# Attention layer of a four-layer graph network: the order of every engine's instructions in a step, changed

**Profile.** How to read it: one execution, slowest core, us unless ns; L and a number is a source line. 1 busy time by engine, 2 the same in 40 slices (tenths; PEclk the granted TensorE clock), 3 DMA queues, 4 the chain that set the end, 5 groups by cost and what they waited for, 6 DMA issues and landing times. The chain is left out here.

```text
span 2389.6 us, 72533 instructions
## 1 busy us (share of the span) xinstructions
PE 2271.5 (95%) x26314; PEld 1789.3 (75%) x26314; DVE 2066.2 (86%) x4622; ACT 1525.9 (64%) x2700; POOL 1495.2 (63%) x1361
## 2 busy tenths in 40 slices
PE   7899999996999999999997989999999999999995
PEld 4677777775777777777774777777777777877774
DVE  5999999997777777777785899999999999999997
ACT  4566666664666666666664666666666666666664
POOL 2677777775534444444442567777778777777776
PEclk9999999998999999999998999999999999999998
DMA  2322222222211112111120222222222222222221
GB/s 76 98 78 71 84 76 72 81 70 72 65 61 53 55 62 63 55 57 55 63 63 29 86 65 84 72 76 78 70 83 78 73 85 77 71 84 72 76 78 54
DMA packets 150721, 168.33 MB, mean 70 GB/s; under 512 B 45670, under 2 KB 150640, under 8 KB 150640
## 3 DMA queue, kind: packets, MB, share of 16 engines
q1 hardware_dynamic: 115824, 158.84, 20.8%
q10 hardware_dynamic: 34816, 8.40, 1.6%
HBM read 115.69 MB, written 50.33 MB: 69 GB/s over the span
## 5 line engine op out<-in xcount | busy, mean ns | idle before, releaser
L1398 DVE SCALAR_TENSOR_TENSOR buf_a<-ps_b,mask 128x512 f16<-128x512 f32 x1152 | 765.8, 678 | 74.8 <-PE ps_b L735 70.2
L735 PE MATMUL ps_b<-s_parts,pick 128*128 128x256 f16 x2304 | 440.5, 273 | 20.9 <-DVE buf_a L1398 20.6
L759 PEld LDWEIGHTS ps_o<-buf_b,buf_a 128*128 128x128 f16 x9216 | 413.0, 97 | 54.0 <-DVE buf_a L1398 1.8
L759 PE MATMUL ps_o<-buf_b,buf_a 128*128 128x66 f16 x9216 | 450.5, 193 | 1.4 <-DVE buf_a L1398 1.3
L735 PEld LDWEIGHTS ps_b<-s_parts,pick 128*128 128x128 f16 x2304 | 208.7, 98 | 120.4 <-DVE buf_a L1398 18.9
L266 PE MATMUL ps_h<-w_hi,x_hi 128*128 128x384 f16 x762 | 252.0, 331 | 14.4 <-DVE x_lo L1371 10.5
L1230 ACT ACTIVATE probs<-masked,neg_max 128x256 f32<-128x256 f32 x384 | 170.1, 500 | 139.1 <-DVE neg_max L1504 136.9
L267 PE MATMUL ps_h<-w_lo,x_hi 128*128 128x384 f16 x762 | 251.7, 330 | 0.0
L268 PE MATMUL ps_h<-w_hi,x_lo 128*128 128x384 f16 x762 | 251.7, 330 | 0.0
L1701 POOL TENSOR_TENSOR buf_d<-buf_d,buf_c 128x768 f32<-128x768 f32 x96 | 242.6, 2527 | 0.6
L1092 ACT ACTIVATE th<-ps_h 128x768 f32<-128x768 f32 x96 | 77.9, 811 | 213.0 <-PE ps_h L268 213.0
(11 more groups left out here) (142 smaller groups left out, 6116.6 us busy)
## 6 DMA issues: line engine op xcount, KB each, us to landing
x_kept<-x_out SPq DMA_DIRECT2D x96, 384.0 KB, 2.6
x_in<-x_kept SPq DMA_DIRECT2D x96, 384.0 KB, 3.3
x_res<-x_kept SPq DMA_DIRECT2D x96, 384.0 KB, 3.1
x_in<-in_x SPq DMA_DIRECT2D x32, 384.0 KB, 3.3
x_res<-in_x SPq DMA_DIRECT2D x32, 384.0 KB, 3.2
out_x<-x_out SPq DMA_DIRECT2D x32, 384.0 KB, 2.5
mask<-in_adjT ACTq DMA_DIRECT2D x96, 64.0 KB, 1.9
pick<-s_parts SPq DMA_DIRECT2D x192, 6.0 KB
```

Of the source, the lines that this page charges most:

```text
L735: last = nc.tensor.matmul(ps_b[:, h % 2, m * N:(m + 1) * N], pick[:, g.p, h, m * P:(m + 1) * P], s_parts[:, g.p, :], start=True, stop=True)
L759: last = nc.tensor.matmul(sums[:, t, h % HALF].rearrange("p r e -> p (r e)"), w_att[:, h % NW, m, t * P:(t + 1) * P], vals[g.p][:, r, m, h ...
L1398: nc.vector.scalar_tensor_tensor(w_att[:, h % NW], ps_b[:, h % 2, :].rearrange("p (m n) -> p m n", m=NT), 0.0, mask[:, g.p], op0=ALU.is_lt ...
```

**Old kernel.**

- median of 3 runs: 2391.22 us (2389.3 to 2392.62)
- profiled execution: 2391.39 us, span 2389.6 us
- granted TensorE clock, mean of the span: 0.984
- busy over the span: TensorE, VectorE, ScalarE, GpSimd: 95%, 86%, 64%, 63%
- busy from 800 to 1200 us, all of it attention layer: TensorE: 97.29, 96.38, 96.81, 97.28 us of each 100
- the same: VectorE: 78.09, 78.93, 77.86, 78.05 us of each 100
- the same: ScalarE: 64.80, 65.73, 66.42, 64.81 us of each 100
- granted TensorE clock in these four stretches: 1.00

**Reference program.**

```python
def _L1_gnn_ref(seq_inputs, Wq, bq, Wk, bk, Wv, bv, Wf, bf, graph_mask):
    q = _heads(seq_inputs @ Wq + bq)
    k = _heads(seq_inputs @ Wk + bk)
    v = _heads(seq_inputs @ Wv + bv)
    scores = jnp.einsum('bhqd,bhkd->bhqk', q, k) / np.sqrt(HEAD_SIZE)
    bias = jnp.where(graph_mask, 0.0, NEG)[:, None]
    probs = jax.nn.softmax(scores + bias, axis=-1)
    ctx = jnp.einsum('bhqk,bhkd->bhqd', probs, v)
    ctx = ctx.transpose(0, 2, 1, 3).reshape(seq_inputs.shape[0], seq_inputs.shape[1], H)
    return ctx @ Wf + bf
...
x = _layernorm(x + _L1_gnn_ref(x, L1_gnn_Wq, ..., adj), axis=-1)
```

**Change tried.** It reorders the calls in `att_step` of TensorE, ScalarE and VectorE. On TensorE the second pair of scores and the first piece of k stand ahead of `transpose_att(b)`, the second and third pieces of k around `attend(g, 0)`; `attend(g, 2)` and `attend(g, 3)` move back, to either side of the transposes of head 4, and the pieces of v and of the output change places. On ScalarE `load_mask`, `negate_mask` and `normalise_apply` come later, and `exp_scores(n, 0)` ahead of the weights' split. On VectorE the low parts of heads 0 and 1 come ahead of `att_divide(b)`. No call is added or left out.

```diff
@@ tensor: att_step
                     project_q(n, (2,))
+                    score_pair(g, 1)
+                    project_k(n, (0,))
                     if finish:
                         transpose_att(b)
+                    project_k(n, (1,))
                     attend(g, 0)
-                    score_pair(g, 1)
-                    project_k(n, (0, 1, 2))
+                    project_k(n, (2,))
                     transpose_probs(g, 2)
...
                     transpose_x(ahead)
                     project_v(n, 0, 0)
-                    attend(g, 2)
                     project_v(n, 0, 1)
                     score_pair(g, 2)
                     project_v(n, 0, 2)
-                    attend(g, 3)
                     if finish:
                         pe.wait_ge(lo_ready.sem, lo_ready.at(ahead))
                         project_out(b, 0, 0)
                     project_v(n, 1, 0)
                     if finish:
                         project_out(b, 0, 1)
+                    project_v(n, 1, 1)
+                    attend(g, 2)
                     transpose_probs(g, 4)
-                    project_v(n, 1, 1)
+                    attend(g, 3)
                     transpose_probs(g, 5)
+                    project_v(n, 1, 2)
                     if finish:
                         project_out(b, 0, 2)
-                    project_v(n, 1, 2)
-                    if finish:
                         project_out(b, 1, 0)
                     score_pair(n, 0)
@@ scalar: att_step
                     exp_scores(g, 1)
-                    load_mask(n)
                     keep_probsT_hi(g, 0)
                     keep_probsT_hi(g, 1)
                     keep_q(n)
                     if is_att(b):
                         att_split_hi(b)
-                    negate_mask(n)
-                    if is_att(b):
-                        normalise_apply(b.prev())
+                    load_mask(n)
                     exp_scores(g, 2)
                     exp_scores(g, 3)
                     keep_probsT_hi(g, 2)
                     keep_probsT_hi(g, 3)
                     split_hi(ahead)
+                    negate_mask(n)
+                    if is_att(b):
+                        normalise_apply(b.prev())
                     exp_scores(g, 4)
                     exp_scores(g, 5)
                     keep_probsT_hi(g, 4)
                     keep_probsT_hi(g, 5)
                     keep_v_hi(n)
+                    exp_scores(n, 0)
                     if n.ends_layer():
                         act.wait_ge(v_ps_ready.sem, v_ps_ready.at(n))
                         split_weights_hi(act, n.layer + 1, W)
                         split_weights_hi(act, n.layer + 1, H)
-                    exp_scores(n, 0)
@@ vector: att_step
+                    keep_probsT_lo(g, 0)
+                    keep_probsT_lo(g, 1)
                     if is_att(b):
                         att_divide(b)
-                    keep_probsT_lo(g, 0)
-                    keep_probsT_lo(g, 1)
                     max_scores(g, 2)
...
                     split_lo(ahead)
-                    if not is_att(b):
-                        normalise_rows(b)
...
                     if is_att(b):
                         add_residual(b)
-                        normalise_rows(b)
+                    normalise_rows(b)
```

**Forecast.** TensorE was taken to bound the attention layer, with one hole of 0.68 us a step; shrinking it to 0.40 gives 31 x 0.28 = 8.7 us off 2391.2, so 2382.5, taken as 2383 us, range 2374 to 2391.

**Outcome.** The edit hardly moved the run time (-0.25%).

| | before | after |
|---|---|---|
| median of 20 runs | 2391.22 us (2389.26 to 2393.42) | 2385.5 us (2381.56 to 2388.68) |
| profiled execution, span | 2391.39 us, 2389.6 us | 2386.59 us, 2384.8 us |
| ratio after to before | | 0.9975, 95% interval 0.9969 to 0.9981 |
| two steps of the attention layer, from the timelines | 903.20 - 860.38 = 42.82 us | 900.46 - 858.01 = 42.45 us |

The kernel is 5.7 us faster. The 31 changed steps account for it: (42.82 - 42.45)/2 x 31 = 5.7 us.

What follows compares the result with a forecast made beforehand.

Steps and rivals of the forecast that it cites:

- another part of the change: Start of TensorE's attention step: second pair of scores meets TensorE after q, shrinking the hole; 31 x 0.28 = 8.7 us.
- one hole in TensorE's work: Attention layer, transposes of the attended values: TensorE idles 0.68 us in a 21.4 us step, waiting for VectorE's division.
- 21 us at most: Ceiling on the gain from the hole at the transposes, over the 31 steps the change acts on.
- this piece and its few tenths: Last piece of v, one output piece earlier, moves VectorE's tail forward a few tenths, so it is free for heads 0 and 1.
- Scores into the hole: After q's last piece TensorE meets the second pair of scores, waiting only for head 1's low part, about 0.35 us.
- would find the division done: Transposes of the attended values: VectorE's division runs beside the scores and first piece of k, so they should not wait.
- from 0.68 to 0.40 us: TensorE's hole per attention step after the change, 0.28 us smaller in each of 31 steps.
- the chain that the prediction worked out: ScalarE's copy of transposed head 1 (0.60), then VectorE's low part (0.69): wait about 0.35 us, plus 0.05 handover.
- just meet ScalarE: VectorE, a few tenths earlier, should be free for heads 0 and 1 just in time to match ScalarE.
- the strongest way to a slower kernel: Later transposes hold ScalarE, head 2's exponentials come late, TensorE stalls 0.5 us a step; about 2399 us, slower 0.11.
- 0.7 us of slack: ScalarE: estimated margin before TensorE needs the second pair's exponentials, which stand behind the split of the attended values.
- about 1.4: Transposes of the attended values, awaited by ScalarE's split, were to come about 1.4 us later.

**Why the prediction came true, and which of its steps did not.**

The change made the kernel 5.7 us faster, 2391.22 to 2385.5 us; 2383 was forecast, with 2374 to 2391 as range. The main cause is one swap at the end of TensorE's step: the last piece of v's projection ahead of the third piece of the output's. With that swap alone the old kernel took 2386.41 us (ratio 0.9976, 0.9967 to 0.9985), and the new kernel without it 2390.7 us (0.9996, 0.9987 to 1.0005). The prediction put the gain down to another part of the change, so that its number came out near was in part luck.

**What bounds the layer.** The prediction took one hole in TensorE's work, 0.68 us in each step of 21.4 us, at the transposes of the attended values. Right. That it is worth 21 us at most was too low by the traces. The last matmul before the wait is shown as 0.27 us of busy time, while such matmuls follow each other every 0.11 us when none waits. TensorE in the kernel before, the last two matmuls of q ahead of a wait that ends at 924.39 (923.66 + 0.27 + 0.46):

```profile
923.55 0.27 PE L836 MATMUL ps_h<-x_lo,w_hi 128*128 128x256 f16 x1
923.66 0.27 PE L836 MATMUL ps_h<-x_hi,w_lo 128*128 128x256 f16 x1
```

So a wait costs its idle time and 0.16 us of lost overlap, and (0.68 + 0.16) x 31 is 26 us. When the hole was gone (swap alone, VectorE's steps written out instead of run in a hardware loop) two steps took 41.14 us instead of 42.82, 0.84 us a step, and the layer from its first to its last v 661.9 us instead of 686.5. The kernel's time fell by less: 20.4 us, from the 2390.6 us of the kernel before, run beside it, to 2370.16 us.

**Why VectorE was late.** The swap lets ScalarE and VectorE take v's halves about half a microsecond earlier. The row maximum of the next graph's first head then starts 1.11 us after its scores have started, not 1.33, and the whole chain behind it (maximum of two heads, residual, normalisation, division) is 0.22 us earlier. In the old kernel with the swap alone TensorE's wait at the transposes fell from 0.91 and 0.46 us in turn to 0.69 and 0.25, and two steps from 42.82 to 42.40 us. The prediction named this piece and its few tenths, but as a condition for the other gain, not as the gain. Most of the rest of the half microsecond is lost in VectorE's loop: written out, with the same swap, the row maximum starts 0.88 us after the scores.

**Scores into the hole.** The step that failed as a cause: the second pair of scores, put ahead of the transposes, was to fill the hole because its inputs are ready earlier. They are hardly earlier where it counts. In the new kernel without the swap the scores waited 0.80 and 0.45 us, mean 0.63, where the transposes had waited 0.68, and the time didn't change measurably. The scores wait for ScalarE's copy of head 1 and VectorE's low part of it, and in no trace does this end sooner than 0.43 us after the last piece of q, also where VectorE's steps are written out. That the transposes, now behind the scores, would find the division done was right: they wait no more.

**The term that was mis-sized: from 0.68 to 0.40 us.** Measured: 0.59 and 0.43 us in turn, mean 0.51. The 0.43 is the chain that the prediction worked out (0.35 and 0.05). The 0.59 is VectorE at the top of its loop, 0.25 us late, where the prediction had it just meet ScalarE; it had both 0.91 and 0.46 before it and took their mean without asking why they differ. Behind the scores the first piece of k then starts 0.06 us after the last copy of q: the next bound. With VectorE's steps written out in the new kernel all waits were 0.43 us and two steps still took 42.44 us; with k's first two pieces waiting for two of the three copies as well, they took 42.16 us.

**The other side.** The forecast named late exponentials of head 2 as the strongest way to a slower kernel and estimated 0.7 us of slack. The transposes that hold ScalarE did come later, by 1.45 and 1.83 us in turn against the last piece of q, where about 1.4 was forecast. But in the new kernel ScalarE's mask and normalisation had been moved out of the way. Put back, they made the exponentials 1.71 us later behind the copy of the transposed values and TensorE wait 1.16 us a step; the difference leaves, as an estimate, 0.55 us of slack. The kernel took 2425.22 us (ratio 1.0138). So the rest of the change can't do without this part of it; what the part gives by itself in the old kernel no run shows.

**What the new start of the step costs.** With VectorE's steps written out, the old order with the swap took 2370.16 us (ratio 0.9913, 0.9900 to 0.9927) and TensorE was busy 100 us in 100; the whole change, so treated, took 2387.76 us (0.9983, 0.9973 to 0.9992). With the scores ahead of the transposes, the wait for VectorE's division has become two waits for ScalarE, for its copy of head 1 and its copies of q, and these stay when VectorE is on time. With VectorE as late as it is in its loop, the two orders take the same time within their intervals (2386.41 and 2385.5 us).

Left open: whether the loop's gaps on VectorE come from its waits against counted values or from the branch alone; both went when the steps were written out. The steps were not written out in the kernel before without the swap, so no run shows what the loop costs there. And in the trace of the swap alone the attention layer from its first to its last v is 3.6 us shorter than in the trace of the whole change (677.5 and 681.1 us), yet the measured times are alike, as what comes after it took 4.0 us more. The granted clock goes with both. From 680 to 700 us it is 1.00 in the one trace and 0.91 in the other, and in the 70 us from the last v on it is 0.83 and 0.88, means over stretches at 1.2 and at 2.4 GHz; for work bound by TensorE these 0.05 would be 3.5 us, an estimate. Why the clock differs there is open.

**What to carry to other kernels.**

When an engine waits for another's last result, follow that engine's list backwards past the instruction it waited for: what shortened this wait was a call some 8 us before it, on which VectorE's chain hung. Before filling a hole with other work, write down for that work, too, which chain ends last, and the one after it; here three bounds (VectorE at its loop's top, the chain over ScalarE's copy of head 1, the copies of q) stood within 0.2 us of each other. If a wait has two values in turn, look for the loop.

**What the runs showed of the hardware.**

A hardware loop of two steps cost VectorE 0.25 to 0.34 us of idle time at its top and 0.41 us inside a step that was not at its top, against the same instructions written out; on the kernel with the swap the written-out steps took the time from 2386.41 to 2370.16 us, on the kernel with the whole change they gained nothing (2385.5 and 2387.76 us), as other waits stood behind VectorE's. The Trainium skill, "Advanced Engine Details and Errata", section Control Flow Timing, gives about 108 ns for a compare-and-branch. The 0.25 to 0.34 us seen at the top are more than that; what else is in them no run shows. "Runtime: NRT & Kernel Launch" of the Trainium skill, section Instruction fetch mechanics, says that a taken branch whose target lies outside the current two pages of instructions stalls the fetch, and that this is one reason why kernels prefer full unrolling where possible. The time of the written-out kernel with the swap agrees with the advice; whether such a stall is in the gaps no trace shows, and part of the loop's cost, gaps of 0.12 and 0.16 us in mid-step, does not stand at its top.

TensorE's idle time in the profile understates a wait by the overlap that it breaks: 0.16 us for each, behind matmuls of 256 columns (0.27 us shown for the last one, 0.11 us from one to the next).

The runs of one kernel differ with the granted clock: after the change 2381.56 to 2384.41 us at a mean of 0.985 or 0.986, and 2386.59 to 2388.68 us at 0.981 to 0.983 (10 runs each); with the swap and VectorE's steps written out all five runs were at 0.983, and they lie within 2369.37 to 2370.92 us.
